# Moving the wide attention's key and value products to another stage of a fused two-layer decoder, with small VectorE operations rewritten

**Trace summary.** One profiled execution on the slowest core, in us unless ns is written; L12 is line 12 of the kernel. 1 busy time (PEld: TensorE's weight loads), 2 busy tenths in 40 slices (PEclk: granted clock), 3 DMA queues, 4 the chain that ended last, 5 costly groups with the idle time before them and its releaser, 6 DMA issues.

```text
span 133.6 us, 2846 instructions; the slowest of 8 cores (133.0 to 133.6 us)
## 1 busy us (share of the span) xinstructions
PE 116.4 (87%) x1067; PEld 86.8 (65%) x1067; DVE 93.5 (70%) x317; ACT 73.9 (55%) x232; POOL 26.5 (20%) x53
## 2 busy tenths in 40 slices
PE   7899799998989999998876979978998888999970
PEld 2163577675756699897662425665887686898950
DVE  3568994599923568998999999882568956354422
ACT  3032885437975699634163217584399999423110
POOL 2308201010001100033454364001102111120101
PEclk9999999999999999999999999999999999999996
DMA  3999999820000000000000000000000000000000
GB/s 105 211 273 248 397 336 310 276 61 2 0 0 5 0 0 0 5 0 0 2 0 0 0 5 0 0 0 5 0 0 2 5 0 0 2 7 0 15 5 20
DMA packets 2702, 7.68 MB, mean 57 GB/s; under 512 B 432, under 2 KB 1696, under 8 KB 2336
## 3 DMA queue, kind: packets, MB, share of 16 engines
q1 hardware_dynamic: 2688, 7.50, 18.9%
HBM read 7.03 MB, written 0.13 MB: 54 GB/s over the span
## 4 chain that ended last, share of the span: by engine, by line
PE 38%; DVE 30%; ACT 17%; issue 8%; DMA 3%; POOL 2%; POOLq 0%; DVEq 0%
ACT big L455 6%; DVE big L656 5%; DVE top L655 4%; PE banks L1024 3%; DVE big L730 3%; PE banks L1014 3%; PE banks L1167 3%; PE banks L1208 3%; PE banks L1045 3%; PE banks L1237 3%; DMA first<-x_dram 3%; PE banks L1201 2%; ACT big L427 2%; PE banks L1172 2%; ACT big L462 2%
## 5 line engine op out<-in xcount | busy, mean ns | idle before, releaser
L319 POOL TENSOR_TENSOR rstd<-variance,powers 128x1 f32<-128x1 f32 x14 | 7.8, 555 | 64.6 <-DVE variance L616 63.1
L427 ACT ACTIVATE big<-banks 128x512 f32<-128x512 f32 (+1 forms) x24 | 13.5, 598 | 2.8 <-PE banks L1024 2.6
L1024 PE MATMUL banks<-first,big 128*128 128x128 f32 (+1 forms) x96 | 13.8, 279 | 1.1 <-ACT big L420 0.7
L1024 PEld LDWEIGHTS banks<-first,big 128*128 128x128 f32 (+1 forms) x96 | 10.5, 140 | 5.2 <-ACT big L420 2.0
L917 PE MATMUL banks<-zeros 128*128 128x512 bf16 x35 | 11.2, 442 | 2.8 <-POOL zeros L304 1.0
L655 DVE TENSOR_REDUCE top<-banks 128x4 f32<-128x512 f32 (+1 forms) x18 | 12.1, 671 | 2.0 <-PE banks L1014 2.0
L656 DVE TENSOR_TENSOR big<-banks,top 128x512 f32<-128x512 f32 (+1 forms) x18 | 12.2, 680 | 0.6
L455 ACT ACTIVATE big<-banks,top 128x120 f32<-128x120 f32 x32 | 11.5, 473 | 0.0
L455 ACT ACTIVATION_READ_ACCUMULATOR big<-banks,top 128x1 f32 x32 | 9.6, 320 | 0.0
L917 PEld LDWEIGHTS banks<-zeros 128*128 128x128 bf16 x35 | 3.3, 107 | 8.7 <-issue 2.1
L1115 PEld LDWEIGHTS banks<-xT,weights 128*128 128x128 f32 x64 | 8.4, 192 | 0.6 <-issue 0.3
(11 more groups left out here) (224 smaller groups left out, 268.7 us busy)
## 6 DMA issues: line engine op xcount, KB each, us to landing
weights<-weights_dram SPq DMA_DIRECT2D x1, 1801.0 KB, 13.8
weights<-weights_dram SPq DMA_DIRECT2D x1, 1410.0 KB, 20.6
weights<-weights_dram SPq DMA_DIRECT2D x2, 512.0 KB, 15.3
weights<-weights_dram SPq DMA_DIRECT2D x1, 768.0 KB, 10.2
weights<-weights_dram SPq DMA_DIRECT2D x1, 449.5 KB, 6.6
row_parts<-dense_part_ SPq DMA_DIRECT2D x3, 112.2 KB, 15.5
weights<-weights_dram SPq DMA_DIRECT2D x1, 259.0 KB, 13.8
weights<-weights_dram SPq DMA_DIRECT2D x1, 256.0 KB, 3.5
```

The costliest lines, as they stand in the source:

```text
L319: pool.tensor_tensor(rstd[s][:, :], var[s][:, :], minus_half, ALU.pow).then_inc(ev[f"rstd{k}"][s], 1)
L427: act.activation(probs[s][0:keys, 4 * T * g:4 * T * g + 4 * T], b[s][g][0:keys, :], ACT.Exp, scale=scale)\
L1024: last = pe.transpose(b[s][g][0:keys, T * j:T * j + T], shifted[s][:, at:at + keys], ident)
```

**Starting point.**

| quantity | value |
|---|---|
| time, median of 3 runs | 135.5 us (135.28 to 135.78) |
| time of the profiled execution | 135.42 us |
| its span on the slowest core | 133.6 us (all cores 133.0 to 133.6) |
| TensorE busy | 116.4 us (87%) |
| VectorE busy | 93.5 us (70%) |
| ScalarE busy | 73.9 us (55%) |
| GpSimd busy | 26.5 us (20%) |
| chain that ended last | TensorE 38%, VectorE 30%, ScalarE 17% |

**Computes.**

```python
x = x + attn0(layernorm(x), ...)             # 16 heads of 8, ALiBi, causal
x = x + xattn0(layernorm(x), ctx, ...)       # 16 heads of 8, context 96 wide, 120 rows, then an MLP
x = x + hyperbolic_experts(layernorm(x), ...)  # 16 experts, top 2, shared expert
x = x + attn1(layernorm(x), ...)             # inner layer norm, gate
x = x + xattn1(layernorm(x), ctx, ...)       # the wide attention: 16 heads of 64
x = x + ffn1(layernorm(x), ...)              # 4 experts, top 1, gelu, end layer norm

# the wide attention: keys and values depend on the context alone
q = x @ w_q; k = context @ w_k; v = context @ w_v    # 128 -> 1024, 96 -> 1024
out = softmax(q k^T * 64 ** -0.5) v; return out @ w_o + b_o

# hyperbolic sums: applied for each chosen expert, then the shared one
def _lresnet(x, y, w):
    z = x + w * y
    inner = -z[..., :1] ** 2 + jnp.sum(z[..., 1:] ** 2, -1, keepdims=True)
    return jnp.sqrt(C) * z / jnp.sqrt(jnp.clip(-inner, EPS))
```

**Patch.** Four things are done. The four products steps wide_v and wide_k and ScalarE's copies of them move from layer 0's attentions to the hyperbolic sums, use banks 2 and 3, and take other waits; the zeros products of those steps are set to 0. Epsilon is no longer added by an operation: the statistics tile has a third group (count 0, mean 0, sum of squares D*eps), filled once, which bn_aggr takes in. Several tensor_scalar operations on one column become scalar_tensor_tensor or tensor_tensor. All four ORDER strings are new, and the lists of signals (not shown) follow the moved steps. Numbers in KEEP_WARM are counts of zeros products for the two slots.

```diff
--- before.py
+++ after.py
...
-KEEP_WARM = {'start': (7, 2, 2), 'x0.proj': (1, 0), 'step0': (3, 5), 'step1': (1, 5), 'step2': (1, 2), 'x4': (1, 3), 'x5': (0, 1), 'x6': (0, 0), 'f.flip': (0, 1), 'f.out': (1, 1)}
+KEEP_WARM = {'start': (7, 2, 2), 'x0.proj': (1, 0), 'step0': (0, 0), 'step1': (0, 0), 'step2': (0, 0), 'x4': (1, 1), 'x5': (0, 1), 'x6': (0, 0), 'f.flip': (0, 1), 'f.out': (1, 1)}
...
@@ -208,7 +209,7 @@
         ctx_both = sb("ctx_in", [CTX_ROWS, B * C])
         ctx_in = [ctx_both[:, C * s:C * s + C] for s in range(SLOTS)]
         res = per_slot("res", [128, D])
-        stats = [per_slot(f"stats{odd}_", [128, 6]) for odd in range(2)]
+        stats = [per_slot(f"stats{odd}_", [128, 9]) for odd in range(3)]
         mv = [per_slot(f"mean_var{odd}_", [128, 2]) for odd in range(2)]
         rstd = per_slot("rstd", [128, 1])
         var = per_slot("variance", [128, 1])
@@ -316,7 +317,8 @@
 
                 def rsqrt(k):
                     pool.wait_ge(ev[f"var{k}"][s], nth(n, f"var{k}"))
-                    pool.tensor_tensor(rstd[s][:, :], var[s][:, :], minus_half, ALU.pow).then_inc(ev[f"rstd{k}"][s], 1)
+                    of = var[s][:, :] if k == 4 else mv[k % 2][s][:, 1:2]
+                    pool.tensor_tensor(rstd[s][:, :], of, minus_half, ALU.pow).then_inc(ev[f"rstd{k}"][s], 1)
 
                 def time(source, done, src, dst):
                     pool.wait_ge(ev[source][s], nth(n, source))
@@ -516,12 +518,12 @@
 
                 def wide_k_out(half):
                     act.wait_ge(ev["lk"][s], nth(n, "lk", half))
-                    act.activation(wk[s][:, 4 * C * half:4 * C * half + 4 * C], b[s][3 * half][:, 0:4 * C], ACT.Copy)\
+                    act.activation(wk[s][:, 4 * C * half:4 * C * half + 4 * C], b[s][2 + half][:, 0:4 * C], ACT.Copy)\
                         .then_inc(ev["lks"][s], 1)
 
                 def wide_v_out(half):
                     act.wait_ge(ev["lv"][s], nth(n, "lv", half))
-                    act.activation(lv[s][0:C, 512 * half:512 * half + 512], b[s][2 * half][0:C, :], ACT.Copy)\
+                    act.activation(lv[s][0:C, 512 * half:512 * half + 512], b[s][2 + half][0:C, :], ACT.Copy)\
                         .then_inc(ev["lvs"][s], 1)
 
                 def wide_q_out(half):
@@ -548,15 +550,15 @@
 
                 return {
                     "x0.xT": lambda: flip_out(0), "a0.q": lambda: q_out(0), "a0.v": lambda: v_out(0, T, "qkv0"),
-                    **attend(0, T, HD ** -0.5), "a1.v": lambda: v_out(1, C, "kv1"), "a0.oT": lambda: o_out(0), "l.k0": lambda: wide_k_out(0),
-                    "l.k1": lambda: wide_k_out(1),
+                    **attend(0, T, HD ** -0.5), "a1.v": lambda: v_out(1, C, "kv1"), "a0.oT": lambda: o_out(0),
                     "x1.xT": lambda: flip_out(1), "a1.q": lambda: q_out(1),
                     **attend(1, C, HD ** -0.5), "a1.oT": lambda: o_out(1), "a1.mlp": mlp_relu,
-                    "l.v0": lambda: wide_v_out(0), "l.v1": lambda: wide_v_out(1),
                     "x2.xT": lambda: flip_out(2), "e.exp": router_exp, "e.shared": shared_silu,
                     "e.silu0": lambda: silus(0), "e.silu1": lambda: silus(1), "e.flip": masks_out, "e.square": square_all, "e.sums": sums_out,
                     "e.time": time_part, "e.square_s": lambda: square_of("shared_oe", 1, 7, "squared"),
-                    "e.square_a": lambda: square_of("oe", 0, 6, "otime_in"), "e.scale": scale_last,
+                    "e.square_a": lambda: square_of("oe", 0, 6, "otime_in"),
+                    "l.v0": lambda: wide_v_out(0), "l.v1": lambda: wide_v_out(1), "l.k0": lambda: wide_k_out(0), "l.k1": lambda: wide_k_out(1),
+                    "e.scale": scale_last,
                     "x4.table": lambda: load_table(ACT.Exp), "x4.xT": lambda: flip_out(4), "a2.q": lambda: q_out(2), "a2.v": lambda: v_out(2, T, "qkv2"),
                     **attend(2, T, HD ** -0.5 / 0.1), "a2.oT": lambda: o_out(2),
                     "x5.xT": lambda: flip_out(5), "l.q0": lambda: wide_q_out(0), "l.q1": lambda: wide_q_out(1),
@@ -575,6 +577,11 @@
             dve.wait_ge(vv_clear, SLOTS)
             for s in range(SLOTS):
                 dve.memset(vv[s][:, :].rearrange("p (h d) -> p h d", d=VW)[:, :, HD:HD + 1], 1.0).then_inc(vv_clear, 1)
+            for s in range(SLOTS):
+                for which, eps in enumerate([1e-5, 1e-5, 1e-12]):
+                    dve.memset(stats[which][s][:, 6:8], 0.0).then_inc(eps_set, 1)
+                    dve.memset(stats[which][s][:, 8:9], D * eps).then_inc(eps_set, 1)
+            dve.wait_ge(eps_set, 6 * SLOTS)
             links = [0] * SLOTS
 
             def clear_part():
@@ -599,22 +606,23 @@
                     dve.memset(pad[s][:, :], 0.0)
 
 
-                def stats_of(k, src=res, eps=1e-5):
+                def stats_of(k, src=res, which=None):
+
                     if k == 0:
                         dve.wait_ge(first_loaded, 16)
                     if k == 1:
                         dve.wait_ge(ev["x_taken"][s], nth(n, "x_taken"))
-                    mean_var = mv[k % 2][s]
-                    link(dve.bn_stats(stats[k % 2][s][:, :], src[s][:, :]))
+                    mean_var, of = mv[k % 2][s], stats[k % 2 if which is None else which][s]
+                    link(dve.bn_stats(of[:, 0:6], src[s][:, :]))
                     hold()
-                    link(dve.bn_aggr(mean_var[:, :], stats[k % 2][s][:, :]))
                     if k == 4:
 
 
-                        ins = dve.tensor_scalar(var[s][:, :], mean_var[:, 1:2], 1.0 + 1e-6, 1e-5 * 1e-6, ALU.mult, ALU.add)
+                        link(dve.bn_aggr(mean_var[:, :], of[:, 0:6]))
+                        dve.tensor_scalar(var[s][:, :], mean_var[:, 1:2], 1.0 + 1e-6, 1e-5 * 1e-6, ALU.mult, ALU.add)\
+                            .then_inc(ev["var4"][s], 1)
                     else:
-                        ins = dve.tensor_scalar(var[s][:, :], mean_var[:, 1:2], eps, None, ALU.add)
-                    ins.then_inc(ev[f"var{k}"][s], 1)
+                        dve.bn_aggr(mean_var[:, :], of[:, :]).then_inc(ev[f"var{k}"][s], 1)
 
                 def norm(k, src=res):
                     dve.wait_ge(ev[f"rstd{k}"][s], nth(n, f"rstd{k}"))
@@ -622,10 +630,12 @@
                                       ALU.subtract, ALU.mult).then_inc(ev[f"xn{k}"][s], 1)
 
                 def centre():
+                    dve.wait_ge(ev["var6"][s], nth(n, "var6"))
                     dve.tensor_scalar(junk[s][:, :], res[s][:, :], mv[0][s][:, 0:1], None, ALU.subtract)\
                         .then_inc(ev["centred"][s], 1)
 
                 def end_centre():
+                    dve.wait_ge(ev["var7"][s], nth(n, "var7"))
                     link(dve.scalar_tensor_tensor(xn[s][:, :], z[s][:, :], mv[1][s][:, 0:1], w(5, "g"),
                                                   ALU.subtract, ALU.mult))
 
@@ -795,11 +805,11 @@
 
                 def length_one():
                     dve.wait_ge(ev["otime"][s], nth(n, "otime"))
-                    dve.tensor_scalar(sm[s][:, 34:35], t1, w1_twice, one_w1w1, ALU.mult, ALU.add)\
+                    dve.scalar_tensor_tensor(sm[s][:, 34:35], t1, w1_twice, one_w1w1, ALU.mult, ALU.add)\
                         .then_inc(ev["inner"][s], 1)
-                    link(dve.tensor_scalar(c3, t1, t3, x13, ALU.mult, ALU.subtract))
+                    link(dve.scalar_tensor_tensor(c3, t1, t3, x13, ALU.mult, ALU.subtract))
                     dve.tensor_scalar(w1t1_one, t1, w1, 1.0, ALU.mult, ALU.add)
-                    link(dve.tensor_scalar(c3, c3, w1, t3, ALU.mult, ALU.add))
+                    link(dve.scalar_tensor_tensor(c3, c3, w1, t3, ALU.mult, ALU.add))
                     dve.tensor_scalar(c3, c3, 0.0, 2.0, ALU.max, ALU.mult)
                     link(dve.tensor_copy(oe[s][:, 0:2 * D].rearrange("p (j d) -> p j d", j=2)[:, :, 0], sm[s][:, 9:11]))
                     link(dve.scalar_tensor_tensor(z[s][:, :], oe[s][:, 0:D], w1, k32("origin"), ALU.mult, ALU.add))
@@ -812,17 +822,17 @@
                                              accum_out=sm[s][:, 8:9]).then_inc(ev["last_in"][s], 1)
                     link(cross(0, 2, 36))
                     cross(1, 2, 38)
-                    link(dve.tensor_scalar(w1x12, x12, w1, None, ALU.mult))
+                    link(dve.tensor_tensor(w1x12, x12, w1, ALU.mult))
 
                 def length_two():
                     dve.wait_ge(ev["rescale"][s], nth(n, "rescale", 0))
-                    dve.tensor_scalar(w2r1_twice, r1, w2_twice, None, ALU.mult)
+                    dve.tensor_tensor(w2r1_twice, r1, w2_twice, ALU.mult)
                     dve.wait_ge(ev["last_time"][s], nth(n, "last_time"))
-                    link(dve.tensor_scalar(c2, t2, w1t1_one, w1x12, ALU.mult, ALU.subtract))
+                    link(dve.scalar_tensor_tensor(c2, t2, w1t1_one, w1x12, ALU.mult, ALU.subtract))
```

(51 more changed lines are left out.)

**Estimate beforehand.** TensorE was taken to bound the kernel between about 20 and 46 us. The terms summed as 135.5 - 3.3 + 1.0 - 1.2 - 1.2 = 130.8 us, range 128.6 to 133.4.

**After the run.** New time over old: 1.0034, so close to no change.

The changed kernel takes 136.09 us (median of 22 runs, 135.42 to 136.50), the kernel before 135.47 us (median of 22, 135.28 to 136.02). The ratio is 1.0034, 95% interval 1.0023 to 1.0046. By the medians above the kernel after is 0.62 us or 0.46% slower, so the change cost a third to a half of a per cent.

The account below looks back on a forecast made before the run.

Parts of the forecast that it names:

- merely replaces: In the hyperbolic sums, about 4.2 us of the 8 us of moved TensorE work was to take the place of zeros products.
- The early gain: Between about 20 and 46 us, taking the wide key and value products out was to bring back 3.3 of 6.6 us.
- the small operations: On VectorE, rewritten conversions and epsilon no longer added by an operation were to save 1.2 us each.
- The charge for the sums: In the hyperbolic sums, moved work not replacing zeros products had to fit into gaps ahead of later products; charged 1.0 us.
- my way to a slower kernel: In the sums, wide products and ScalarE's copies go first, so the chain waits 7 us: about 137 us; chance of slower 0.05.
- the conversions: Seven rewritten tensor_scalar operations on each slot's chain, each worth 50 to 105 ns, were to give about 1.2 us.
- epsilon: At six normalizations per slot, dropping the addition was to save 0.2 us at half of the twelve: 1.2 us.
- The twelve memsets: Added where VectorE waited 2.0 us for x, they were charged nothing.

**Why the prediction was wrong.**

I forecast 130.8 us, 4.7 us under the kernel before, with 0.90 on faster. The measured time is 136.09 us, 0.6 us over it. The direction was wrong, and the cause is TensorE's clock.

**The main cause.** The wide key and value products that were taken off the early path were also what TensorE did while it waited for normalizations, and the zeros products kept it at work in a third such wait. With them gone, TensorE was nearly idle in three places (0.12 us of work in 1.8, 1.57 in 3.2, 0.82 in 2.9, on the slowest core), and after each its clock was granted at half for about 3.3 us. With zeros products put into these waits alone, 17 of them, the kernel took 133.01 us instead of 136.09 us, and every core had a clock of 0.991 or more instead of 0.961 to 0.987. So the clock cost 3.08 us. With the two early waits filled and the third left open the kernel took 134.52 us: 1.57 us for the two early stretches, 1.51 us for the one near 79 us.

**The step that failed.** I wrote that 4.2 us of the moved work "merely replaces" zeros products, and the sum had no term for the clock. Three things were wrong in it. I counted zeros products as time to be used, when the rows of before, with a clock of 0.9 or more in all slices but the last, show only the state that they and the wide products kept up. I looked at where the work arrives, the hyperbolic sums, whose clock indeed stayed at 1.00 from 46 to 77 us with no zeros in them, but not at where it left: in the trace of before the wide keys, at 27.09 us, stand right ahead of slot 1's transpose of xn, at 28.97 us, and I did not ask what TensorE would do in that wait without them. And I counted the 17 zeros products that the three steps of the sums lose, but not the two that the step behind them, ahead of slot 1's next such transpose, loses as well: there five became one, and the third stretch followed.

**The early gain: right kind, size too large.** I expected 3.3 us back from taking the products off the early path. In the kernel after with the small operations put back as they were and the three waits filled, slot 0's router product, which stands behind all the work of that path, starts at 42.15 us instead of 44.50 us (the first VectorE operation on x starts at 4.08 and 4.09 us in the two), so 2.35 us came back. I thought ScalarE would take over the chain; it was VectorE: in the kernel after, on core 0, which kept its clock there, VectorE is at work for 8.76 of the 9.0 us from 25.7 to 34.7 us, with the two slots' maxima and subtractions of the cross-attention, and the chain of waits passes through it.

**The charge for the sums: too small.** I charged 1.0 us for the products' new place in the hyperbolic sums. The same pair of traces shows slot 1's last addition of the sums at 75.81 us instead of 76.64 us, so of the 2.35 us only 0.83 us was left: 1.5 us was given back. About half of it had a single cause, which I had named only as my way to a slower kernel: ScalarE's scaling of the last state stood behind its copies of the wide keys. With the waits filled and the scaling put ahead of the second key copy the kernel after took 132.25 us instead of 133.01 us, 0.76 us less. Of the rest, TensorE's order and the two slots' overlapping work may be the cause; that was not tried. In all the move was worth 1.11 us at full clock, where my terms gave 2.3 us.

**The small operations: about half.** I gave them 2.4 us, half for the conversions and half for epsilon; alone in the kernel before they brought 1.34 us (134.23 us instead of 135.57 us). The conversions were eight per slot, where I counted seven, and each saved about 53 ns and not up to 105: two column operands cost 208 to 215 ns in the new form where they cost 264 to 268 in the old, one costs 154 to 160 where it cost 208 to 214. I had priced the new form from an operation with one column operand (159 ns) and set it against an old one with two (264 ns). Sixteen times 53 ns is 0.85 us. If all of that counted, about 0.5 us is left for epsilon, which at 0.18 us a time (from the start of bn_aggr to that of the scaling, 1.11 us before and 0.93 us after, at slot 0's x1) is some three of the twelve normalizations where I took six. The twelve memsets at the start cost nothing, as forecast: VectorE still waited 1.76 us for x behind them on the slowest core.

**How the terms add up.** At full clock: 1.34 us for the small operations, 1.11 us for the move (134.44 us with the waits filled, instead of 135.55 us), 2.45 us together, and 2.56 us when both were in one kernel (135.57 - 133.01). So at full clock 133.0 us, not 130.8 us; and the clock's 3.1 us on top makes 136.1 us. The strongest way to a slower kernel that I named, the sums waiting 7 us for the wide products, did not happen: the sums gave back 1.5 us in all, and 0.76 us of that is shown to be a wait that this way named.

**What to carry to other kernels.**

Before work is moved out of a stage, ask what the engine does with the time in which it stood: if it filled a wait of TensorE, either leave some filler there or expect that the next products may run at half clock, as they did on most cores here. Read the granted clock by core, in slices and then in windows around the waits, not as one mean, since on eight cores the one that lost the clock most often sets the time. And price a changed operation against one with the same number of column operands, not against the cheapest of its form.

**What the runs showed of the hardware.**

- The same program, waits and all, loses the clock on some cores and keeps it on others: in the kernel after with the small operations put back as they were, TensorE of core 1 did 1.84 us of work from 24.0 to 27.8 us and stayed at 1.00, that of core 2 did 1.76 us and then ran at 0.50 for 6.2 us. In the kernel after, cores lost it once, twice or three times. The Trainium skill, in "TensorE: Matmul & The Clock Gate", section "What's actually happening", describes the window in which activity is watched as free-running, not restarted by a kernel; these runs fit that, but none here sets the phase.
- A first stretch of about 3.3 us at half clock lengthened a core's span by about 1.6 us, early or late: in the kernel after the four cores with one stretch took 132.0 to 132.4 us, where with the waits filled the three cores that kept 1.000 took 130.3 to 130.7 us. Further stretches cost less: two cores with two took 133.4 us, two with three took 133.8 and 134.4 us. Why was not tried.
- TensorE kept its full clock with all eight cores at work: with the waits filled it is busy for 89% of each core's span, and no slice of any core is under 9 tenths but the last.
- bn_aggr over three groups took 191 ns against 177 ns over two, so the third group, which holds epsilon, costs 14 ns and saves an operation of 153 ns.
